# Order of the output sums and of the flag in the top-64 stages, and three heads in each turn of the loop

**Profiler page.** How to read it: one execution, slowest core, us unless ns; L and a number is a source line. 1 busy time by engine, 2 the same in 40 slices (tenths; PEclk the granted TensorE clock), 3 DMA queues, 4 the chain that set the end, 5 groups by cost and what they waited for, 6 DMA issues and landing times. The chain is left out here.

```text
span 9869.5 us, 164232 instructions
## 1 busy us (share of the span) xinstructions
PE 7384.9 (75%) x30924; PEld 2873.3 (29%) x30924; DVE 6915.2 (70%) x47725; ACT 4440.3 (45%) x8379; POOL 3933.2 (40%) x2613
## 2 busy tenths in 40 slices
PE   6888557766666656999677777767767889999983
PEld 2222222222222223565222222222223422222222
DVE  2655289999999996455599999999997243343323
ACT  1444145556565554111466666656656422222220
POOL 1000044445444443122255555545544035555550
PEclk7888655555555556899665655556655899999986
DMA  2000200000000000000100000000000311111103
GB/s 59 22 23 18 45 7 7 7 4 7 4 7 4 7 4 2 26 19 6 36 5 8 4 8 4 8 4 4 8 4 2 134 39 38 31 28 38 31 16 81
DMA packets 85578, 199.43 MB, mean 20 GB/s; under 512 B 25265, under 2 KB 39599, under 8 KB 80815
## 3 DMA queue, kind: packets, MB, share of 16 engines
q1 hardware_dynamic: 73390, 174.17, 6.5%
q10 hardware_dynamic: 11264, 16.79, 0.7%
HBM read 123.17 MB, written 66.95 MB: 19 GB/s over the span
## 5 line engine op out<-in xcount | busy, mean ns | idle before, releaser
L2097 DVE TENSOR_REDUCE l1xc_part_max<-l1xc_by_query 128x1 f32<-128x512 f32 (+1 forms) x1024 | 558.2, 571 | 898.1 <-PE l1xc_by_query L1956 881.8
L768 DVE MAX8 l1ac_cand<-l1ac_score 128x8 f32<-128x32 f32 x8192 | 957.3, 185 | 50.9 <-ACT l1ac_score L675 25.1
L2055 ACT ACTIVATE l1xc_prob<-l1xc_less_max 128x512 f32<-128x512 f32 (+1 forms) x832 | 451.2, 594 | 1147.8 <-PE l1xc_less_max L1970 982.2
L768 DVE MAX8 l1ac_cand<-keep_xT 128x8 f32<-128x32 f32 x8192 | 953.9, 184 | 4.4
L768 DVE MAX8 l0xc_cand<-l0xc_score 128x8 f32<-128x25 f32 (+1 forms) x8192 | 894.4, 176 | 43.7 <-ACT l0xc_score L675 29.1
L550 POOL TENSOR_SCALAR l1ac_lost<-l1ac_score,l1ac_tops 128x2048 bf16<-128x2048 f32 x128 | 695.6, 5434 | 527.6 <-DVE l1ac_tops L787 484.8
L703 ACT ACTIVATE l1ac_prob<-l1ac_less_max 128x512 f32<-128x512 f32 x1024 | 602.3, 592 | 665.2 <-PE l1ac_less_max L596 661.3
L768 DVE MAX8 l0xc_cand<-keep_xT 128x8 f32<-128x25 f32 (+1 forms) x8192 | 896.2, 177 | 4.4
L550 POOL TENSOR_SCALAR l1ac_lost<-keep_xT,l1ac_tops 128x2048 bf16<-128x2048 f32 x128 | 695.9, 5437 | 365.3 <-DVE l1ac_tops L787 365.3
L1918 POOL TENSOR_TENSOR l1xc_total<-l1xc_total,l1xc_prob 128x2048 f32<-128x2048 f32 (+1 forms) x176 | 793.9, 4511 | 71.7 <-POOL l1xc_v_tile L1928 71.4
L703 ACT ACTIVATE l0xc_prob<-l0xc_less_max 128x512 f32<-128x512 f32 (+1 forms) x832 | 489.0, 592 | 648.7 <-PE l0xc_less_max L596 647.9
(11 more groups left out here) (461 smaller groups left out, 15142.9 us busy)
## 6 DMA issues: line engine op xcount, KB each, us to landing
l1xc_k<-wide_k SPq DMA_DIRECT2D x32, 400.2 KB, 5.2
moe_w<-in_L_ffn_mlp_w_dram SPq DMA_DIRECT2D x16, 512.0 KB, 4.1
wide_q<-l1xp_full SPq DMA_DIRECT2D x8, 1024.0 KB, 3.9
wide_q_parts<-l1xp_parts SPq DMA_DIRECT2D x16, 512.0 KB, 5.6
l1xc_q_hm<-wide_q_parts SPq DMA_DIRECT2D x32, 256.0 KB, 3.8
l1xc_q<-wide_q SPq DMA_DIRECT2D x32, 256.0 KB, 5.6
wide_sums<-l1xc_o_out ACTq DMA_DIRECT2D x64, 128.0 KB, 2.3
l1xf_num<-wide_sums SPq DMA_DIRECT2D x16, 512.0 KB, 11.5
```

The lines of the kernel that those rows point to most:

```text
L768: seg = nc.vector.max(new[:, j:8 * NSEG:NSEG], score[i % 4][:, a:a + w])
L2055: nc.scalar.activation(prob[0:n, buf(j), c], yP[c % 2][0:n], ACT.Exp).then_inc(y_taken, 1)
L2097: nc.vector.tensor_reduce(part_max[:, i % 2, c:c + 1], a_bank(i, c)[:, 0:w], AX.X, ALU.max).then_inc(a_taken, 1)
```

**Old kernel.**

| | before |
|---|---|
| median of 3 runs | 9845.44 us (9834.27 to 9868.88) |
| the profiled execution | 9871.3 us, its span 9869.5 us |
| TensorE busy | 7384.9 us (75%) |
| VectorE busy | 6915.2 us (70%) |
| ScalarE busy | 4440.3 us (45%) |
| GpSimd busy | 3933.2 us (40%) |
| mean granted TensorE clock | 0.703 of full speed |

**Reference program.**

```python
scores = jnp.einsum('bhqd,bhkd->bhqk', qh, kh) / np.sqrt(DHEAD)
vals, idx = jax.lax.top_k(scores, topk)              # topk = 64
scores = jnp.full_like(scores, neg).at[bI, hI, qI, idx].set(vals)
probs = jax.nn.softmax(scores, axis=-1)
ctx = jnp.einsum('bhqk,bhkd->bhqd', probs, vh)
```

**Change tried.** In each slot TensorE now does the first two units, then the output sums, then the third unit, and only then the matmul of the flag; before, the sums came first and the third unit came after the flag. ScalarE takes the finished output sums after its second exponential, where it took them ahead of the first. And the loop over heads 1 to 15 on TensorE, ScalarE, VectorE and GpSimd has a body of three heads and runs 5 turns, where it had a body of one head and ran 15.

```diff
+    TURN = 3
@@ slots (PE, ACT, POOL)
-            with eng.Fori(1, H) as h:
-                for i in range(QT):
-                    slot(h, i, True, True)
+            with eng.Fori(0, (H - 1) // TURN) as g:
+                for t in range(TURN):
+                    for i in range(QT):
+                        slot(TURN * g + t + 1, i, True, True)
@@ slot of TensorE
-                if exists(h, i):
-                    sums(hq, cq, kq)
                 todo = []
                 ...
                 for x in todo[0:2]:
                     unit(*x)
+                if exists(h, i):
+                    sums(hq, cq, kq)
+                for x in todo[2:3]:
+                    unit(*x)
                 if settles(h, i):
                     it = (i - SET) % QT
                     flag(h * QT + i - SET, it, 4 * hq + cq if exists(h, i) else 0)
                     if it % 4 == 3:
                         turn(h if i >= SET else h - 1, it // 4)
-                for x in todo[2:3]:
-                    unit(*x)
                 if ending:
                     combine(hq, cq, h * QT + i - SET + 1 if settles(h, i) else H * QT)
@@ slot of ScalarE
                 ending = exists(h, i) and quad_before(h, i)[2] == 3
-                if ending:
-                    take_sums(*quad_before(h, i)[0:2])
                 ...
                 for x in todo[1:2]:
                     weigh(*x)
+                if ending:
+                    take_sums(*quad_before(h, i)[0:2])
                 if settles(h, i):
                     flag(h * QT + i - SET, it)
@@ VectorE
-            with dve.Fori(1, H) as h:
-                for i in range(QT):
-                    tile(h * QT + i, i, (i - 2) % QT)
+            with dve.Fori(0, (H - 1) // TURN) as g:
+                for t in range(TURN):
+                    for i in range(QT):
+                        tile((TURN * g + t + 1) * QT + i, i, (i - 2) % QT)
```

**Effect.** Faster: a run takes 2.3% less time than it did.

| | before | after |
|---|---|---|
| median | 9857.16 us (9834.27 to 9875.64, 4 runs) | 9624.32 us (9587.97 to 9650.67, 4 runs) |
| span of the profiled execution | 9869.5 us | 9608.2 us |
| first top-64 stage, VectorE's first to last segment search | 2566.6 us | 2497.1 us |
| second top-64 stage, the same | 2770.5 us | 2616.5 us |

The kernel became faster: the ratio is 0.977, with a 95% interval from 0.9746 to 0.9794, some 227 us. That is twice what was forecast, and outside the range. The two profiled executions lie 261 us apart, and the two stages give 69.5 + 154.0 = 223.5 us of that. The other 38 us lie outside the stages, in code that the change doesn't touch: 9 us less ahead of the first, 25 us more between the two, 54 us less behind the second.

A forecast was written before the change was run, and what follows sets the result against it. The prediction took VectorE to bound both top-64 stages, with only its idle time to win: 9845 - 85 (loop turns) - 20 (earlier flag) = 9740 us, 8 times in 10 between 9680 and 9810 us.

The forecast's parts named there:

- VectorE bounds both stages and only its idle time can be won: Both top-64 stages: VectorE busy 2339 of 2500 and 1968 of 2100 us; only some 160 and 130 us idle winnable.
- ten turns fewer in each stage give 85 us: Loop turns in both top-64 stages: about 4 us a turn in the first, 4.5 us in the second, 85 us saved.
- the longer code costs nothing: Loop body of three heads: same straight list of instructions, only longer, so no new cost expected.
- the flag comes earlier, worth 20 us: Second stage: moving the sums starts exponentials and count up to 1.9 us earlier; 20 of 70 us flag waits won.
- The way to the other side: TensorE and ScalarE index arithmetic, third unit delaying flag: 190 us less 85, about 9950 us; slower by over 0.3%: chance 0.06.
- 70 us of the second stage: VectorE's waits for the flag's copy: 55.9 us in 1900 us, taken as about 70 us over the second stage.
- a flag that comes 1.9 us earlier: TensorE's slot: sums behind the first two units let exponentials and count start up to 1.9 us earlier, flag somewhat earlier.

**Why the prediction was wrong.**

The main cause of the 233 us: TensorE did the output sums at the head of each slot, inside a closed chain of TensorE and ScalarE (sums, first unit, exponential, count, flag, later units, scores, copies, and the next slot's sums). In the second top-64 stage a round of it took 9.9 to 10.5 us, and 11.6 us in the slot of every four that has a `combine`, where VectorE needs 9.86 us for its tile; so the flag was late and VectorE waited. With the sums behind the second unit, and ScalarE's take of them behind its second exponential, the count started at 10.8 us after the tile's start in place of 14 to 16, and the flag was copied at 14.2 in place of 17 to 19, where VectorE starts to read it at about 16.7. The smaller cause is the loop: ten turns fewer in each stage gave 88 us of the two stages' time without the new order, and 50 us beside it. The new order alone, with one head a turn, brought the kernel to 9693.49 us, 1.6% off, and its two stages were 174 us shorter. With the sums alone put back at the head of the slot, the changed kernel went from 9624.32 to 9749.12 us; with ScalarE's take alone put back, to 9697.37 us. The two don't simply add: with three heads a turn and nothing of the new order, the kernel took 9785.33 us.

Point by point:

- That VectorE bounds both stages and only its idle time can be won: right as to what can be won. Its busy time stayed at 6900 us, and its idle time in 2100 us of the second stage fell from 132 to 21 us. But in the second stage the pace before was that of the chain: ScalarE's copies waited for VectorE in 13 slots of 176, and in the changed kernel in 164 of 183.
- That ten turns fewer in each stage give 85 us: right. With three heads a turn alone the two stages became 88 us shorter and the kernel took 9785.33 us, 0.8% less. Beside the new order the same step gives less, 50 us in the two stages, because part of a turn's cost was the late flag after it: of the first stage's waits before, 39.1 us in 14 waits were for the flag, each in the last tile of a turn, and with the new order and one head a turn there was none.
- That the longer code costs nothing: not so at the jump, though too little to show in the time. On TensorE the loop's branch took 0.2 us in the median with one head a turn and 3.6 us with three, and on GpSimd the next instruction of its queue came 0.2 us behind the branch with one head and 2.4 to 2.7 us with three. On VectorE these were 2.7 to 3.0 us either way. The Trainium skill, "Runtime: NRT & Kernel Launch", section "Instruction fetch mechanics", says that the sequencer streams straight code in the background and that a taken branch to code outside its window has to wait for a fetch. The traces agree in kind: between the jumps no cost of the longer code shows, and at the jump the short bodies of TensorE and GpSimd went on almost at once and the long ones did not. Each turn saved still gave 4.4 us in the old order and 2.5 us in the new one (50 us for 20).
- That the flag comes earlier, worth 20 us: the way was right, and the size was off by a factor of seven to eight. This is the step that failed. The order alone gave 162 us by its ratio and 51 + 122 = 174 us in the two stages; added to three heads a turn it gave 135 us in the stages.
- The way to the other side, that the arithmetic of the loop's index and the third unit cost 190 us: this did not happen. With three heads a turn and nothing else changed the two stages were 88 us shorter.

The 20 us came from three mistakes. The first was to count only the idle time that carried the flag's name, 70 us of the second stage, although waits of VectorE named "issue" went away with it. In the whole second stage the flag's waits fell from 76.4 us to 0 and those named "issue" from 65.6 to 8.0; in the first stage, where no wait of VectorE's list bore the flag's name, "issue" fell from 75.7 to 15.8 us, of which the order alone took 34.5. The view of the flag's own tile would have told more: it puts 39.1 us of VectorE's waits in the first stage down to the flag and 98.3 us in the second, and with the order alone none in either. The second mistake was to see a flag that comes 1.9 us earlier, and not a chain that gets shorter in every slot. The sums of 1.94 us were in the chain, and it had no slack: ScalarE's copies, which in the changed kernel wait some 2.6 us a slot for VectorE, hardly ever waited for it. The third was not to compare the chain's round, 9.9 to 10.5 us and 11.6 with a `combine`, with VectorE's 9.86. Four rounds took 42.2 us against 39.4 for four tiles. Once the chain is shorter than the tile, lateness doesn't add up from slot to slot: in the changed kernel no wait for the flag is left in the second stage, and 9.8 us in the first.

Why the second stage gave more: it has 2048 keys, so all four slots of a group carry four units. The first has 1601 keys, 13 tiles of keys, so the fourth slot of a group carries one unit, and the chain can catch up there. That fits the trace of the kernel before: in the first stage VectorE, 7.2 us into its tile, let ScalarE's copies go in the slot that follows the short one, and in the second stage the copies began 7.7 to 9.5 us into the tile in almost all slots, where the changed kernel has 7.56 in most. No run took this apart.

The third unit ahead of the flag, named in the change beside the sums, is no part of the gain. Put back behind the flag it left the second stage at 2616.5 us, and the kernel took 9603.58 us against 9624.32; the 95% intervals of the two overlap, so no gain is claimed for either place, though the trace shows 9.8 us of flag waits in the first stage, all where the loop turns, that go away with it.

**What to carry to other kernels.**

Where two engines wait for each other in turn, follow one slot round until the same instruction comes again, and hold the period against the tile of the engine that is the bound. If the period is longer, work that only has to be done at some time in the slot, as sums whose result is used much later, belongs beside the other engine's longest step. What it wins is at most the excess of the period over that tile, summed over all slots, the long ones above all: here 2.7 us for four slots. Don't price such a move by the waits that carry the late tile's name, since part of the lateness stands under other names, and the view of the late tile itself finds more of it (here 39.1 us in a stage where VectorE's list had none); and test the loop's turn and the order apart, since the trace before mixes them in the same tile.

**What the runs showed of the hardware.**

A turn of the loop cost more than its branch. Twenty turns fewer made the two stages 88 us shorter in the old order, 4.4 us each, and 50 us in the new order, 2.5 us each. The Trainium skill, "Advanced Engine Details and Errata", section "Control Flow Timing", gives about 108 ns for a compare-and-branch; the traces have 40 to 56 ns for the loop's branch on VectorE, ScalarE and GpSimd, so the branch itself is the small part. What follows it is the larger one: on VectorE the next instruction of its queue came 2.7 to 3.0 us later at each jump back, on ScalarE 2.3 us and more.

How long the jump back takes went with the length of the loop's body on two engines. TensorE's branch (name, count: min/median/max in ns) with one head a turn, in the kernel before:

```profile
L422 PEldq COMPARE_BRANCH  x30: 83/215/221, 1561.4 to 7586.1; - x30
```

and with three, in the kernel after:

```profile
L423 PEldq COMPARE_BRANCH  x10: 83/3626/4999, 1852.4 to 7376.8; - x10
```

With the new order and one head a turn the median was 215 ns, with the old order and three heads 3677 ns, so it is the longer body and not the order: some 1230 recorded instructions of TensorE against 3670. On GpSimd, with 208 against 610, the next instruction came 0.2 us behind the branch against 2.4 to 2.7. ScalarE (412 against 1232) and VectorE (1490 against 4467) paid it either way.

TensorE's granted clock differed with the order of the same work. In the second stage it was 0.59 of full speed with waits of 2.2 us ahead of each flag, and 0.70 with one wait of about 4 us ahead of the scores; a stretch at 0.5 is 1.2 GHz, one at 1.0 is 2.4 GHz, and these means lie between. In three slots of the second stage, from 5861 to 5892 us, the kernel before stayed at 0.50, with TensorE busy for 23.4 of 31 us. In the same stage the kernel after was granted 1.00 from 5755.6 to 5762.4 us, through a wait of 4 us; then 0.50 up to 5765.8, while TensorE worked 3.24 of 3.3 us; then 1.00 again up to 5772.7, over the next wait. The output sums took 1.94 us at 0.50, and 1.41 where the clock rose within them. That the way the waits lie is what sets the clock isn't shown.
